# Key tiles of 128 tokens, and first feed-forward products in four row strips

### What does this kernel compute?

```python
# feed-forward of each window layer, 32 -> 128 -> 32 channels, on every token
x = gelu(layer_norm(x, g2, be2) @ fw1 + fb1) @ fw2 + fb2 + x

# linear attention: q, k have 16 heads of 32 features; pos = 1.57 * arange(3136) / 3136
k = elu(x @ wk_w.T + wk_b) + 1
kv_cos = einsum('bshx,bshz->bhxz', k * cos(pos), v)     # sums over all 3136 tokens s
kv_sin = einsum('bshx,bshz->bhxz', k * sin(pos), v)
```

### What was edited?

The linear attention's keys are taken in tiles of 128 tokens: six for each group, and the last 16 tokens of all four groups in one more step (columns 752 to 783 of each group in column strips of 32, of which the first 16 have weight 0), 25 steps in place of 28. The cosine and sine weights of the new tiles are laid out once at the start (`wave`), by transposing a table that is there. The first feed-forward products contract over the 32 partitions of their own group alone, where they took all 128 with zeros in the other weights' rows. The three merging tables have new numbers.

```diff
+KTILE = 128
+KCOLS = QTOK // KTILE
+REST = QTOK - 32
+KSTEPS = KCOLS * GROUPS + 1
 EXPERTS = 8
 MIXES = GROUPS * EXPERTS // 4
 XG_SLOTS = 8
@@ -171,7 +175,7 @@
     steps = [("center", 0, j) for j in range(2)] + [("norm", 0, j) for j in range(2)] + [("scale", 0, j) for j in range(2)]
...
-    steps += [("key", k) for k in range(KEYS + 2)]
+    steps += [("key", k) for k in range(KSTEPS + 2)]
...
-AFTER_PE = (1, 3, 0, 1, 1, 1, 0, 2, 0, 0, 3, 3, 4, 3, 0, 1, 3, 0, 2, 2, 1, 2, 0, 1, 2, 1, 0, 2, 0, 0, 2, 1, 2, 2, 1,
-            1, 4, 4, 1, 1, 0, 0, 1, 3, 2, 4, 4, 5, 1, 1, 0, 0, 3, 0, 0, 2, 3, 4, 0, 4, 0, 3, 1, 2, 3, 3, 4, 1, 4, 1,
-            1, 2, 0, 2, 1, 1, 2, 0, 1, 0, 2, 0, 1, 3, 1, 4, 2, 6, 6, 1, 0, 0, 0)
+AFTER_PE = (2, 2, 0, 3, 0, 0, 1, 1, 0, 0, 1, 8, 1, 3, 0, 3, 1, 1, 3, 2, 2, 0, 0, 1, 1, 2, 1, 0, 1, 1, 2, 2, 4, 0, 4,
+            1, 2, 0, 0, 1, 1, 4, 3, 3, 1, 2, 3, 1, 0, 0, 0, 0, 1, 3, 1, 3, 2, 0, 8, 0, 1, 2, 0, 2, 2, 4, 4, 2, 2, 3,
+            0, 2, 0, 1, 2, 0, 2, 1, 0, 0, 2, 0, 2, 3, 5, 6, 2, 5, 1, 1, 0, 0, 0)
...
+                    for c in range(KCOLS):
+                        nc.tensor.transpose(lbank[c // 3][:, 128 * (c % 3 + 1):128 * (c % 3 + 2)], C("cs")[:, c * KTILE:(c + 1) * KTILE], ident)
+                    for g in range(GROUPS):
+                        r = slice(32 * g, 32 * g + 32)
+                        last = mm(lbank[2][r, 128:160], lrs[r, 0, 0:32], ident[r, r])
...
                     for g in range(GROUPS):
-                        bank = w_claim(pe, n, ("h", t, j, g))
-                        mm(bank[:, 0:HALF], W(f"w1{t}")[:, g * HID:(g + 1) * HID], xh[:, j, 0:HALF]).then_inc(w_fill(("h", t, j, g)), 1)
+                        bank, rows = w_claim(pe, n, ("h", t, j, g)), slice(32 * g, 32 * g + 32)
+                        mm(bank[:, 0:HALF], W(f"w1{t}")[rows, g * HID:(g + 1) * HID], xh[rows, j, 0:HALF]).then_inc(w_fill(("h", t, j, g)), 1)
...
-                        for k, c in enumerate(range(4 * half, min(4 * half + 4, TILES))):
-                            last = nc.tensor.transpose(bank[0:TILE, k * 128:(k + 1) * 128], lxh[:, c * TILE:(c + 1) * TILE], ident)
+                        for k, c in enumerate(range(4 * half, min(4 * half + 4, KCOLS))):
+                            last = nc.tensor.transpose(bank[:, k * 128:(k + 1) * 128], lxh[:, c * KTILE:(c + 1) * KTILE], ident)
+                        if half == 1:
+                            for g in range(GROUPS):
+                                r = slice(32 * g, 32 * g + 32)
+                                last = mm(bank[r, 256:256 + CH], lxh[r, REST:QTOK], ident[r, r])
...
-                    if k < KEYS:
-                        g, c = k // TILES, k % TILES
+                    if k < KSTEPS - 1:
+                        g, c = k // KCOLS, k % KCOLS
                         bank = l_claim(pe, n, ("zk", k))
                         if c == 0:
                             pe.wait_ge(split_placed[g], 16 * len(SPLIT_SLOTS) * (n + 1))
-                        mm(bank[0:TILE, :], xsa[:, g, c * TILE:(c + 1) * TILE], wsa[:, 0, :], stop=False)
-                        mm(bank[0:TILE, :], xsb[:, g, c * TILE:(c + 1) * TILE], wsb[:, 0, :], start=False).then_inc(l_fill(("zk", k)), 1)
-                    if k >= 3 and k % 2 == 1:
-                        k -= 3
+                        mm(bank[:, :], xsa[:, g, c * KTILE:(c + 1) * KTILE], wsa[:, 0, :], stop=False)
+                        mm(bank[:, :], xsb[:, g, c * KTILE:(c + 1) * KTILE], wsb[:, 0, :], start=False).then_inc(l_fill(("zk", k)), 1)
+                    elif k == KSTEPS - 1:
+                        bank = l_claim(pe, n, ("zk", k))
+                        for g in range(GROUPS):
+                            mm(bank[32 * g:32 * g + 32, :], xsa[:, g, REST:QTOK], wsa[:, 0, :], stop=False)
+                        for g in range(GROUPS):
+                            last = mm(bank[32 * g:32 * g + 32, :], xsb[:, g, REST:QTOK], wsb[:, 0, :], start=False)
+                        last.then_inc(l_fill(("zk", k)), 1)
+                    if k >= 3 and k % 2 == 1 or k == KSTEPS + 1:
+                        k -= 3 if k < KSTEPS + 1 else 2
                         bank = l_claim(pe, n, ("g",)) if k == 0 else lbank[lplace[("g",)][0]]
                         if k == 0:
                             pe.wait_ge(xs_ready, nth(n, 2, 1))
-                        pe.wait_ge(k_ready, nth(n, KEYS, k + 1))
-                        for odd in range(2):
-                            g, c = (k + odd) // TILES, (k + odd) % TILES
-                            last = mm(bank[64 * odd:64 * odd + 64, :], xs[:, c * GROUPS + g, :, :].rearrange("p i d -> p (i d)"), kf[:, (k + odd) % 4, :],
-                                      start=k == 0, stop=k == KEYS - 2)
-                        if k == KEYS - 2:
+                        pe.wait_ge(k_ready, nth(n, KSTEPS, min(k + 1, KSTEPS - 1)))
+                        for odd in range(min(2, KSTEPS - k)):
+                            g, c = (k + odd) // KCOLS, (k + odd) % KCOLS
+                            at = c * GROUPS + g if g < GROUPS else KSTEPS - 1
+                            last = mm(bank[64 * odd:64 * odd + 64, :], xs[:, at, :, :].rearrange("p i d -> p (i d)"), kf[:, (k + odd) % 4, :],
+                                      start=k == 0, stop=k + 2 + odd >= KSTEPS)
+                        if k == KSTEPS - 1:
                             last.then_inc(l_fill(("g",)), 1)
...
-                    nc.scalar.activation(ex[0:TILE, s[1] % 3, :], bank[0:TILE, :], ACT.Exp, bias=C("minus1", TILE)).then_inc(e_ready, 1)
+                    nc.scalar.activation(ex[:, s[1] % 3, :], bank[:, :], ACT.Exp, bias=C("minus1")).then_inc(e_ready, 1)
...
-                    V.tensor_copy(xs[:, :, 0, CH - 1], C("cost", TILE))
-                    V.tensor_copy(xs[:, :, 1, CH - 1], C("sint", TILE))
                     dve.wait_ge(setup_pe, 3)
+                    for k in range(2):
+                        for b in range(2):
+                            src = lbank[b][:, 128:512].rearrange("p (c g k d) -> p c g k d", c=3, g=GROUPS, k=2)[:, :, :, k, 0]
+                            V.tensor_copy(wave[:, k, 12 * b:12 * b + 12].rearrange("p (c g) -> p c g", g=GROUPS), src)
+                        step(V.tensor_copy(wave[:, k, KSTEPS - 1:KSTEPS], lbank[2][:, 128 + 16 * k:129 + 16 * k]))
+                        V.tensor_copy(xs[:, :, k, CH - 1], wave[:, k, :])
...
-                    V.scalar_tensor_tensor(out=kf[:, k % 4, :], in0=ex[0:TILE, k % 3, :], scalar=1.0,
-                                           in1=lbank[lplace[("zk", k)][0]][0:TILE, :], op0=ALU.min, op1=ALU.max).then_inc(k_ready, 1)
+                    dve.wait_ge(e_ready, nth(n, KSTEPS + 2 * BLOCKS, k))
+                    V.scalar_tensor_tensor(out=kf[:, k % 4, :], in0=ex[:, k % 3, :], scalar=1.0,
```

More of the change, by code:

```diff
@@ L232, in linear_fills @@
         elif s[0] == "key":
-            if s[1] < KEYS:
+            if s[1] < KSTEPS:
                 f.append((ROTA[s[1] % 3], ("zk", s[1])))
@@ L268, in linear_fills @@
     return f
-AFTER_PE = (1, 3, 0, 1, 1, 1, 0, 2, 0, 0, 3, 3, 4, 3, 0, 1, 3, 0, 2, 2, 1, 2, 0, 1, 2, 1, 0, 2, 0, 0, 2, 1, 2, 2, 1,
-            1, 4, 4, 1, 1, 0, 0, 1, 3, 2, 4, 4, 5, 1, 1, 0, 0, 3, 0, 0, 2, 3, 4, 0, 4, 0, 3, 1, 2, 3, 3, 4, 1, 4, 1,
-            1, 2, 0, 2, 1, 1, 2, 0, 1, 0, 2, 0, 1, 3, 1, 4, 2, 6, 6, 1, 0, 0, 0)
[L275 to L280, removed]
+AFTER_PE = (2, 2, 0, 3, 0, 0, 1, 1, 0, 0, 1, 8, 1, 3, 0, 3, 1, 1, 3, 2, 2, 0, 0, 1, 1, 2, 1, 0, 1, 1, 2, 2, 4, 0, 4,
+            1, 2, 0, 0, 1, 1, 4, 3, 3, 1, 2, 3, 1, 0, 0, 0, 0, 1, 3, 1, 3, 2, 0, 8, 0, 1, 2, 0, 2, 2, 4, 4, 2, 2, 3,
+            0, 2, 0, 1, 2, 0, 2, 1, 0, 0, 2, 0, 2, 3, 5, 6, 2, 5, 1, 1, 0, 0, 0)
+AFTER_ACT = (4, 1, 0, 0, 0, 2, 1, 0, 1, 0, 0, 9, 3, 1, 1, 1, 2, 1, 2, 4, 0, 2, 0, 2, 0, 1, 0, 0, 2, 1, 2, 2, 3, 1, 1,
+             8, 3, 1, 2, 0, 0, 0, 0, 2, 0, 2, 0, 7, 0, 1, 1, 0, 2, 2, 0, 0, 8, 1, 4, 0, 0, 2, 0, 0, 0, 2, 3, 0, 0, 8,
+             0, 1, 7, 0, 2, 0, 0, 0, 4, 0, 1, 2, 3, 0, 1, 0, 0, 2, 16, 2, 0, 0, 0)
+AFTER_DVE = (2, 3, 2, 0, 0, 1, 0, 1, 0, 0, 3, 5, 2, 1, 2, 0, 4, 1, 7, 0, 0, 1, 0, 0, 0, 1, 1, 0, 2, 2, 2, 5, 3, 0, 2,
+             0, 5, 2, 0, 0, 1, 2, 2, 2, 0, 4, 1, 0, 0, 3, 0, 1, 0, 3, 1, 3, 2, 4, 2, 1, 3, 0, 1, 4, 8, 2, 1, 1, 1, 1,
+             1, 0, 3, 1, 0, 2, 0, 2, 1, 0, 1, 2, 2, 0, 0, 14, 5, 0, 2, 0, 0, 0, 0)
 def merged_steps(after=AFTER_PE):
@@ L338, in build @@
         lxh = sb("lxh", [128, QTOK])
-        xs = sb("xs", [TILE, KEYS, 2, CH])
+        xs = sb("xs", [KTILE, KSTEPS, 2, CH])
         ex = sb("ex", [128, 3, BANK])
-        kf = sb("kf", [TILE, 4, FEAT])
+        wave = sb("wave", [KTILE, 2, KSTEPS])
+        kf = sb("kf", [KTILE, 4, FEAT])
         gs = sb("gs", [128, FEAT])
@@ L460, in build @@
             l_read[("acc", j)] = (y_ready, 2, j)
-        for k in range(KEYS):
-            l_read[("zk", k)] = (k_ready, KEYS, k)
+        for k in range(KSTEPS):
```

(25 more changed lines are left out.)

### Where does the old version spend its time?

One profiled execution on the slowest core, in us unless ns is written; L12 is line 12 of the kernel. 1 busy time (PEld: TensorE's weight loads), 2 busy tenths in 40 slices (PEclk: granted clock), 3 DMA queues, 4 the chain that ended last, 5 costly groups with the idle time before them and its releaser, 6 DMA issues.

```text
span 6606.2 us, 138047 instructions
## 1 busy us (share of the span) xinstructions
PE 6058.8 (92%) x57845; PEld 3105.8 (47%) x57908; DVE 4619.1 (70%) x9657; ACT 3453.4 (52%) x6721; POOL 411.9 (6%) x164
## 2 busy tenths in 40 slices
PE   7999999999999999999999999999999999999997
PEld 4444444444444444444444544444444444444442
DVE  4677676677677676777776766777776767767775
ACT  3555455554555554555545555545555455555452
POOL 0000000000000000000000000000000000000000
PEclk7999999999999999999999999999999999999998
DMA  1000000000000000000000000000000000000000
GB/s 49 8 23 23 22 13 13 23 23 23 16 15 17 23 23 23 12 14 23 23 23 16 18 13 23 23 23 14 11 23 23 23 17 17 13 23 23 21 14 20
DMA packets 93115, 131.17 MB, mean 20 GB/s; under 512 B 22092, under 2 KB 75468, under 8 KB 91992
## 3 DMA queue, kind: packets, MB, share of 16 engines
q1 hardware_dynamic: 92504, 122.34, 7.4%
HBM read 19.48 MB, written 12.85 MB: 5 GB/s over the span
## 4 chain that ended last, share of the span: by engine, by line
PE 61%; DVE 29%; ACT 8%; issue 2%; DMA 0%; SPq 0%; ACTq 0%; DVEq 0%
PE lbank L605 32%; PE wbank L605 23%; PE wbank L706 5%; DVE vbd L1195 4%; DVE pr L1208 3%; DVE mx L1206 3%; DVE qf L1287 2%; DVE kf L1273 2%; DVE qf L1323 2%; ACT ex L1015 2%; ACT pts L978 1%; DVE xs L1266 1%; ACT pr L975 1%; ACT xw L953 1%; DVE xl L1221 1%
## 5 line engine op out<-in xcount | busy, mean ns | idle before, releaser
L1297 DVE TENSOR_TENSOR qf<-qf,lbank 128x392 f32<-128x392 f32 x1024 | 534.7, 558 | 379.8 <-PE lbank L605 367.0
L978 ACT ACTIVATE pts<-wbank 98x392 f32<-98x392 f32 x1024 | 506.4, 495 | 510.6 <-PE wbank L706 510.4
L1008 ACT ACTIVATE ex<-lbank,cst 112x512 f32<-112x512 f32 x896 | 576.6, 685 | 325.6 <-PE lbank L605 325.6
L1273 DVE SCALAR_TENSOR_TENSOR kf<-ex,lbank 112x512 f32<-112x512 f32 x896 | 582.3, 682 | 217.2 <-ACT ex L1008 216.4
L1057 POOL TENSOR_TENSOR kbd<-ks,cst 128x1568 f32<-128x1568 f32 x128 | 359.2, 2827 | 5939.3 <-DVE ks L1187 5939.3
L975 ACT ACTIVATE pr<-pr 113x392 f32<-113x392 f32 x1024 | 539.7, 527 | 349.5 <-DVE pr L1208 344.9
L1015 ACT ACTIVATE ex<-lbank,cst 128x392 f32<-128x392 f32 x1024 | 551.2, 585 | 311.6 <-PE lbank L605 308.1
L1206 DVE TENSOR_REDUCE mx<-wbank 113x8 f32<-113x392 f32 x1024 | 573.3, 560 | 179.4 <-PE wbank L605 175.9
L605 PE MATMUL wbank<-xh,wts 128*128 128x392 f32 x1536 | 578.0, 516 | 97.7 <-DVE xh L1178 68.7
L706 PE MATMUL wbank<-cst,pr 113*98 113x113 f32 x4096 | 603.0, 270 | 55.9 <-ACT pts L978 51.0
L1287 DVE SCALAR_TENSOR_TENSOR qf<-ex,lbank 128x392 f32<-128x392 f32 x1024 | 533.8, 558 | 121.6 <-ACT ex L1015 116.5
(11 more groups left out here) (163 smaller groups left out, 9235.4 us busy)
## 6 DMA issues: line engine op xcount, KB each, us to landing
qf<-lxh SPq DMA_DIRECT2D x512, 98.0 KB, 2.2
xsa<-lxparts SPq DMA_DIRECT2D x512, 49.0 KB, 1.9
xin<-x_dram SPq DMA_DIRECT2D x32, 392.0 KB, 4.5
xsb<-lxparts SPq DMA_DIRECT2D x256, 49.0 KB, 1.9
out_dram<-yo SPq DMA_DIRECT2D x32, 392.0 KB, 3.2
qf<-weights_dram SPq DMA_DIRECT2D x1, 1600.0 KB, 6.1
qf<-consts_dram SPq DMA_DIRECT2D x1, 1536.0 KB, 10.7
cst<-consts_dram SPq DMA_DIRECT2D x1, 1434.0 KB, 7.5
```

What stands on the lines that cost most here:

```text
L978: nc.scalar.activation(pts[:, (u - 2) % PTS_SLOTS, :, :, :].rearrange("p a b (m q) -> p (a b) m q", m=2), bank[0:2 * WTOK, :].rearrange("p ...
L1008: nc.scalar.activation(ex[0:TILE, s[1] % 3, :], bank[0:TILE, :], ACT.Exp, bias=C("minus1", TILE)).then_inc(e_ready, 1)
L1273: V.scalar_tensor_tensor(out=kf[:, k % 4, :], in0=ex[0:TILE, k % 3, :], scalar=1.0, in1=lbank[lplace[("zk", k)][0]][0:TILE, :], op0=ALU.mi ...
L1297: V.tensor_tensor(qf[:, u, :], qf[:, u, :], bank[:, 0:HALF], ALU.mult).then_inc(qn_ready, 1)
```

### What were the times without the change?

| what | value |
|---|---|
| time of the profiled execution / its span | 6608.05 us / 6606.2 us |
| granted TensorE clock, mean | 0.981 |
| busy over the span: TensorE (PE), VectorE (DVE), ScalarE (ACT) | 6058.8 us (92%), 4619.1 us (70%), 3453.4 us (52%) |
| one image in the merged part, 3000 to 3204 us: PE, DVE, ACT busy | 189.88, 145.67, 108.31 of 204 us |
| chain that ended last: PE, DVE, ACT | 61%, 29%, 8% |

### Did it help?

Run time went down by 1.5%.

The changed kernel takes 6507.96 us (median of 4 runs, 6506.96 to 6509.26) against 6607.03 us before (median of 4): 99 us less, a ratio of 0.9851 with a 95% interval of 0.9834 to 0.9868. The forecast was 6430 us; 6508 lies inside its range, but only 56% of the forecast gain came.

A forecast was written before the change was run, and what follows sets the result against it. PE was taken to bound the merged part, busy 189.88 of 204 us an image. Savings of 8.0 and 2.2 us make 10.2, 7.2 after the GELU, 5.5 after other waits; times 32, 176 us, so 6430 us, range 6345 to 6535.

The forecast's parts named there:

- four row strips: First feed-forward products of a half: strips overlap, 0.8 to 0.9 us in place of 2.9 us, saving 8.0 us an image.
- 25 key steps in place of 28: Linear attention's key tiles: three steps of 28 go, taking 2.2 us an image off PE's stream.
- the GELU leaves the second layer 1 us of its 4 us: Layer 1 feed-forward: one and no linear step cover the GELU, so only 1 us of 4 us saved counts.
- the GELU of four banks still takes 2.56 us: Feed-forward: the GELU of four banks keeps its 2.56 us, and the second products follow it.
- other waits take perhaps a quarter: Waits across the image, on VectorE above all, cut the remaining 7.2 us an image to 5.5 us.
- a risk that might cost something: New tables place linear steps before inputs are ready: waits grow 11.5 us an image, about 6650 us; slower given 0.05.

### Why the gain was 99 us and not 177 us

The forecast said 6430 us, within 6345 to 6535 us, and the time is 6508 us. It had four steps, of which the last failed, and the third rested in part on a wrong reading.

1. That four row strips take 0.8 to 0.9 us where four products over 128 partitions took 2.9 us, was right: they take 0.94 us at the full clock, so 1.9 us less in each of four halves of an image. The Trainium skill, TensorEngine Tiling (Array Packing), section Key Properties, says that tiles run independently of each other; the trace agrees, with those 0.94 us against 2.87 us.

2. That 25 key steps in place of 28 take 2.2 us an image off PE's stream was right as a count of products: by the durations of the changed kernel's products they take about 2.4 us off it. No run shows that this time reaches the kernel.

3. That the GELU leaves the second layer 1 us of its 4 us was right in kind and near in size, as four GELUs stand between the two products with nothing to fill the time. PE's idle time ahead of the second products rose from 0.7 to 52.5 us, and these products, which now start one at a time, are busy 29 us longer: 81 us, 2.5 us an image, where 3 us had been set. What failed in it is the reading that the GELU of four banks still takes 2.56 us: that was the time of four GELUs that each waited for a product of its own. With the four banks full at once they take 2.02 us, at 588 ns for one as before, and this is why the second half of the second layer got 0.53 us shorter (4.32 to 3.79 us), where its products saved 1.93 us and would by the chain of 2.56 us have saved nothing. The first GELU starts no sooner, 0.93 us after the first product in both kernels. With the GELU cut to 49 of the 392 columns in the changed kernel, 78 us went, 71 us of them at these products. The Trainium skill, TensorEngine Tiling (Array Packing), section PSUM Bottleneck, says that tiling makes TensorE faster but not what empties the banks, which may then become the limit; the trace agrees, with those 52.5 us.

4. The step that failed is "other waits take perhaps a quarter" of the 7.2 us an image that were left: 1.7 us by its rounding, 54 us in all. By the first three steps as measured, 7.7 and 2.4 less 2.5 us, 7.6 us an image should have come; 3.2 us came (images 203.75 us apart before, 200.51 us after), so 4.4 us were lost. Most of it is shown by the run that keeps the new tiles and tables and undoes the strips: the tiles and the tables together did not gain but cost 35 us (6642.6 us against 6607.6 us before). PE's busy time fell by 85 us there and its idle time rose by 120 us: the score products wait for VectorE 36.8 us more, the variance products for ScalarE 37.1 us more, and the products of the attention's values and its projection 39 us more. These waits belong to the new tables and not to the tiles. The variance products wait 55.2 us in every run with the new tables and 18 us in every run with the old ones, whichever the tiles; the values' products 23.7 and 23.8 us against 3.6 and 3.7 us; the score products 98 to 111 us against 61 to 71 us. The tables were laid out anew for shorter products, and they moved waits as well as steps.

So the main cause of the measured gain is the row strips: with the new tiles and tables kept and the strips alone undone, the kernel takes 6642.6 us, and with them 6508.0 us, 134.6 us less. They take 238 us off the products; 81 us of it comes back at the second products. Tiles and tables together give back 35 us of the 134.6 us. How much the strips bring depends on the tables, though.

The forecast had treated the tables as a risk that might cost something: PE's waits would grow by 11.5 us an image, to about 6650 us. They grew by 5.0 us an image (547 to 708 us in all). But the tables are also the condition for the gain. With the old tables (less three key steps where the tiles are new) the strips gain only 20.7 us in the kernel before (6586.9 us) and 39 us with the new tiles (6721.5 to 6682.4 us). A large part of the cause shows in TensorE's granted clock. With waits on PE close together it falls from 2.4 to 1.2 GHz for 3 to 14 us: in the kernel before with the strips alone at a wait of 1.97 us, where a wait of 1.32 us before the change left it at its full level, and with the new tiles alone behind waits of 1.37, 0.59 and 0.72 us. The mean clock was 0.981 before and in the changed kernel, but 0.968 with the strips alone, 0.962 with the tiles alone and 0.949 with both and the old tables. In that last kernel PE idles 720 us against 708 us in the changed one and is busy 162 us longer with the same products, which is nearly all of the 174 us between them. For the strips under the old tables the clock is not all of it: in the kernel before they took 106 us off PE's busy time and added 76 us of idle time, and under the new tables and tiles 177 us and 40 us. The Trainium skill, TensorE: Matmul & The Clock Gate, section What's actually happening, says of this clock: "the default state is throttled, and activity releases the throttle"; the windows of these traces agree, with 0.50 granted behind the waits of the new tiles alone and 1.00 in the 4 us that hold two of them.

What stays open: what the tiles are worth by themselves. Alone under the old tables they cost 115 us (6721.5 us), and with 28 tiles put back under the new ones the kernel is 230 us slower (6737.5 us), but in both runs the steps were taken out or put in at one place that was not laid out for it. Tables laid out for 28 tiles and strips were not tried, and neither were the new tables with nothing else.

### What carries over to other kernels?

Products in strips deliver together, and the first of them can be read no sooner than before: what reads them starts when it started before, and gains only the time that it spent waiting for the later ones (here 0.54 us, of 1.93 us that the products lost). Keep the saving by putting other work between the products and what waits for their reader. In a merged stream, work taken off the busiest engine may be what filled another chain's round trip: read the waits around the place it leaves before counting it as a gain, and lay the merge out anew with the change, not after it. In the time of a chain of operations, such as the four GELUs, look for what each of them waited for before carrying it over to a new kernel. Compare the granted clock of two kernels before comparing their busy times.

### What did the runs show of the hardware that was not expected?

A few short waits cost far more than their length. In the kernel before with the new tiles alone, three waits of 2.7 us in all, none over 1.4 us, were followed by 10 us at half the clock in both of the images looked at. With the same products and about the same idle time, two orders of the steps differed by 162 us in PE's busy time (5797.4 and 5959.4 us), by the clock (0.981 and 0.949).

Four float32 products in strips of 32 rows and 128 columns are about as fast together as four in strips of 128 rows and 32 columns: 0.94 and 0.87 us for eight records. The first of the four row strips is read by its GELU 0.93 us after it started, no sooner than a product over all 128 rows. The remainder step's eight bf16 products in column strips took 0.44 us, as long as two full ones.
